# Three PSUM banks for transposed scores and two for row scores, in place of two and three

## The chip, the cores and the metric

The kernel runs on one core of one Trainium2 chip. Its time is the device time of one execution in microseconds (us); before the change the median of three runs is 297.16 us (297.03 to 297.99). Engines: PE is TensorE (PEld its weight loads), DVE is VectorE, ACT is ScalarE, POOL is GpSimd, SP issues the DMAs.

## The reference, cut to what matters

A gated cross-attention block with an int8 feed-forward product, on 16 batches. x has 112 rows of 256 per batch, the context 375 rows of 256, and there are 16 heads of 16 dimensions.

```
q, k, v = LN(x) @ Wq.T + bq, ctx @ Wq.T + bq, ctx @ Wq.T + bq      # split into 16 heads
scores  = where(mask == 0, -1e9, q k^T / 4)                        # 112 x 375 for each head
x1      = x + tanh(g_xattn) * (softmax(scores) v @ Wo.T + bo)
out     = x1 + tanh(g_ffn) * int8_product(LN(x1), rhs)             # scale of lhs by row, of rhs by column
```

## The kernel before, in words

Every score is computed twice on PE, from operands split into three bf16 parts and stacked over 96 partitions. The first time it is laid out by rows of q (112 x 375, one head at a time, tile `rows_ps`), and DVE takes the maximum of each row (`max_of_row`, line 769). The second time it is transposed (128 keys x 4 heads x 112 rows of q, tile `st_ps`), with the negated maximum coming in through three more rows of the stack; ACT takes the exponential (`exp`, line 595) into `p_t`, and PE multiplies `p_t` with v into `o_ps` (`pv`).

The order is written out by hand for each engine. Time goes in periods `t` of 12 units `u`, one batch to a period: in period t PE makes the row scores of batch t+1, the transposed scores and the product with v of batch t (a unit is four heads by one chunk of 128 keys), and smaller jobs for other batches (projections, transposes, output product) by the tables `JOBS`, `FIRST_JOBS` and `LAST_JOBS`. `ROW_HEADS = (1, 2, 1, 2, 1, 1, 1, 2, 1, 2, 1, 1)` says how many row scores stand at the head of each unit; here the 16 heads of a batch are called h0 to h15, so the units begin with h0; h1 h2; h3; h4 h5; h6; h7; h8; h9 h10; h11; h12 h13; h14; h15. On PE a unit is: its row scores (`row_scores`), one unit of transposed scores (`scores_t(n + 1)`), its jobs, and in every third unit 24 products with v. DVE takes the maxima in the same order, with its other work for the block between them.

The eight PSUM banks are shared out as follows: NR for `rows_ps`, NT for `st_ps`, one `o_ps`, and NJ = 2 that the jobs use in turn. A row score r is written into bank r % NR, so that before it PE waits until DVE is done with row r - NR (line 459); a unit n of transposed scores is written into bank n % NT, and PE waits for the exponential of unit n - NT (line 473). Each engine works its queue in order: what stands behind such a wait waits too.

At the end the two row banks 0 and 1 hold the last group's product and its transposes, and `keep_warm` puts matmuls on constants into `warm_ps` between the last steps. Names and lines below: `row_scores` 453 to 461, `scores_t` 463 to 483, `keep_warm` 530 to 534, all matmuls issued by the helper `mm` on line 365.

Of the kernel before, what the change touches and what calls it, by code (L numbers as in the profile page):

```python
# [49 lines left out]
def flamingo_gated_block(nc, x, ctx_t, mask, g_xattn, g_ffn, wq_t, bq, wo_t, bo, rhs_t, out):  # L50
    NB, S, D = x.shape
# [3 lines left out]
    H = 16  # L55
# [7 lines left out]
    UNITS = NG * KC  # L63
# [1 line left out]
    STACK = TERMS + 3  # L65
    VW = DK + 1
    O_ROWS = 32 * (G - 1) + VW
    NR, NT, NJ, NP_, NB4 = 3, 2, 2, 6, 4
    MB, NC = 4, 4
    assert NB % MB == 0 and NB % 2 == 0  # L70

    with ExitStack() as stack_:
# [3 lines left out]
        def bank(name):  # L76
            return stack_.enter_context(nc.psum_tensor(name, [P, 512], F32))

        def sem(name):
            return stack_.enter_context(nc.semaphore(name))  # L80
# [77 lines left out]
        rows_ps = [bank(f"rows_ps{i}") for i in range(NR)]  # L158
        st_ps = [bank(f"st_ps{i}") for i in range(NT)]
        o_ps = bank("o_ps")  # L160
        job_ps = [bank(f"job_ps{i}") for i in range(NJ)]
        ot_last_ps, o_last_ps, warm_ps = rows_ps


        s_wq = sem("wq_loaded")
# [31 lines left out]
        s_max = sem("row_max_ready")  # L197
        s_mpart = sem("max_parts_ready")
        s_st = sem("scores_t_ready")
        s_p = sem("p_ready")  # L200
# [155 lines left out]
        def _(pe):  # L356
# [7 lines left out]
            def mm(out_, lhs_t, rhs, start=True, stop=True):  # L364
                return nc.tensor.matmul(out_, lhs_t, rhs, start=start, stop=stop, skip_group_check=True)  # L365
# [163 lines left out]

            def keep_warm(count):  # L530
                if count:
                    pe.wait_ge(s_max, H * NB)
                for _ in range(count):
                    mm(warm_ps[:, 0:P], ones[:, :], ones[:, :])

            def period(t, masked):
                for u in range(UNITS):
                    n = UNITS * t + u
                    if has(t + 1):
                        for h in heads_in(u):  # L540
                            row_scores(t + 1, h)
                    if 0 <= n + 1 < UNITS * NB:
                        scores_t(n + 1, masked)
                    for kind, b in jobs_at(t, u):
                        bank_free(kind, b)
                        run[kind](b).then_inc(s_job[kind], 1)
                    if t == NB and u == 3:
                        last_group_transpose()
                    keep_warm(KEEP_WARM.get((t, u), 0))
                    if n == LAST_GROUP + 1:  # L550
                        for m in range(n - 1 - KC, n):
                            pv(m)
                    elif LAST_GROUP < n - 1 < UNITS * NB:
                        pv(n - 1)
                    elif 0 <= n - 1 < LAST_GROUP - 1 and (n - 1) % KC == KC - 1:
                        for m in range(n - KC, n):
                            pv(m)
# [625 lines left out]
```

## Time and profile before

| | before |
|---|---|
| median of 3 runs | 297.16 us |
| the profiled execution's own time | 295.54 us |
| its span, first to last instruction | 293.7 us |
| PE matmuls busy | 271.0 us, 92% |
| DVE busy | 232.6 us, 79% |
| ACT busy | 189.0 us, 64% |
| mean granted TensorE clock | 0.989 |

The times of the trace are us from the start of the span. "Idle before" is the time in which an engine did nothing ahead of an instruction, and the name behind it is what ended it. From about 72 us to 244 us the kernel repeats one period after another; before that the pipeline fills, and the mask is still applied by an extra matmul in each unit of transposed scores; from 244 us on the periods lack the jobs of the batches that would follow.

### The profile page before, as it was taken

To read this page: it belongs to the slowest core of one execution; us is meant where nothing else is said; L and a number is where in the kernel's file an instruction comes from. 1 tells how busy PE (TensorE), PEld (TensorE's weight loads), DVE (VectorE), ACT (ScalarE), POOL (GpSimd) and SP (SyncE) were. 2 spreads that over 40 slices of the span, in tenths; PEclk is the share of its full clock that TensorE was granted. 3 is DMA by queue.
4 is the path that set the end of the run, shared out by engine and by line. 5 is a ranking of instruction groups with operands and counts; after the bars stand their busy time and mean duration, and the time that the engine had idled before them with its cause. 6 is when DMAs were issued, how large, how long until landed. Compare 5 with 4: busy or idle time off the path is not lost.

```text
span 293.7 us, 9761 instructions
## 1 busy us (share of the span) xinstructions
PE 271.0 (92%) x3303; PEld 195.9 (67%) x3303; DVE 232.6 (79%) x799; ACT 189.0 (64%) x459; POOL 175.3 (60%) x425
## 2 busy tenths in 40 slices
PE   7596789999999999999999999999999999998882
PEld 6363465767777677777777777777676777666661
DVE  5658576877989798888889797989797988988363
ACT  8633459756667576767676766667576767576620
POOL 2566634644767675867767575767675867544241
PEclk9979999999999999999999999999999999999997
DMA  7767866950544546364454444545546343500001
GB/s 216 179 156 217 229 132 193 260 157 19 154 129 137 160 108 190 107 172 123 123 159 130 139 125 135 146 128 148 151 110 185 107 108 109 136 4 3 14 21 36
DMA packets 37538, 38.61 MB, mean 131 GB/s; under 512 B 17280, under 2 KB 35056, under 8 KB 37488
## 3 DMA queue, kind: packets, MB, share of 16 engines
q1 hardware_dynamic: 37488, 37.97, 46.8%
q8 instruction: 28, 0.46, 0.6%
q14 instruction: 22, 0.18, 0.2%
HBM read 11.57 MB, written 1.84 MB: 46 GB/s over the span
## 4 chain that ended last, share of the span: by engine, by line
PE 59%; issue 9%; DVE 7%; POOL 7%; SPq 6%; DMA 6%; ACT 5%; POOLq 0%; ACTq 0%; DVEq 0%
PE job_ps L365 19%; PE o_ps L365 11%; PE st_ps L365 11%; PE rows_ps L365 10%; SPq L290 5%; PE job_ps L378 3%; DVE masked_scores L769 3%; DMA bo_row<-bo_in 2%; DMA q_stack<-m_t 2%; ACT p_t L595 2%; ACT k_part L610 2%; PE job_ps L406 2%; DMA x_sb<-x_in 1%; POOL final L1098 1%; PE job_ps L433 1%
## 5 line engine op out<-in xcount | busy, mean ns | idle before, releaser
L769 DVE CUSTOM_DVE_ANT_0 masked_scores<-rows_ps,penalty 112x375 bf16<-112x375 f32 x256 | 131.3, 543 | 29.2 <-PE rows_ps L365 28.7
L595 ACT ACTIVATE p_t<-st_ps 128x448 f32<-128x448 f32 (+1 forms) x192 | 103.5, 542 | 38.4 <-PE st_ps L365 37.8
L365 PE MATMUL rows_ps<-k_stack,q_stack 96*112 96x375 bf16 x256 | 76.2, 338 | 2.7 <-DVE row_max L769 2.3
L365 PEld LDWEIGHTS st_ps<-q_stack,k_stack 99*128 99x128 bf16 x768 | 55.8, 99 | 27.1 <-ACT p_t L595 6.7
L365 PE MATMUL st_ps<-q_stack,k_stack 99*128 99x112 bf16 x768 | 69.4, 212 | 2.9 <-DMA q_stack<-m_t 0.8
L365 PE MATMUL job_ps<-ctx_sb,wq_sb 128*128 128x375 f32 x128 | 48.8, 505 | 1.8 <-DMA bq_sb<-bq_in 1.2
L365 PE MATMUL o_ps<-p_t,v_ones 128*17 128x112 f32 x1512 | 49.2, 261 | 0.0
L365 PEld LDWEIGHTS rows_ps<-k_stack,q_stack 96*112 96x112 bf16 x256 | 29.1, 128 | 21.1 <-issue 9.1
L365 PEld LDWEIGHTS o_ps<-p_t,v_ones 128*17 128x17 f32 x1512 | 33.0, 97 | 11.0 <-issue 6.6
L1023 POOL TENSOR_TENSOR k_part<-k_rest,k_part 128x375 bf16<-128x375 f32 x32 | 28.6, 894 | 19.5 <-DVE k_part L778 15.6
L603 ACT ACTIVATE k<-job_ps,bq_sb 128x375 f32<-128x375 f32 x32 | 18.4, 574 | 29.4 <-PE job_ps L365 29.3
L1015 POOL TENSOR_TENSOR k_rest<-k,k_part 128x375 f32<-128x375 f32 x32 | 28.0, 874 | 4.6 <-ACT k_part L610 4.4
L365 PEld LDWEIGHTS job_ps<-ctx_sb,wq_sb 128*128 128x128 f32 x128 | 22.5, 194 | 11.1 <-DMA bq_sb<-bq_in 1.4
L1073 POOL TENSOR_SCALAR var<-mv 112x1 f32<-112x1 f32 x16 | 3.4, 212 | 39.1 <-DVE mv L857 39.1
L378 PE MATMUL job_ps<-ident,k 128*128 128x128 f32 (+1 forms) x96 | 20.2, 294 | 1.2 <-ACT q L637 1.2
L769 DVE DVE_READ_ACCUMULATOR2_ANT row_max<- 112x1 f32 x256 | 20.8, 81 | 0.0
L619 ACT COPY v_ones<-job_ps 128x256 f32<-128x256 f32 (+1 forms) x48 | 17.5, 367 | 2.0 <-PE job_ps L378 1.6
L365 PE MATMUL job_ps<-y_t,wq_sb 128*128 128x112 f32 x128 | 17.6, 280 | 1.0 <-ACT y_t L628 1.0
L365 PE MATMUL job_ps<-wo_sb,attn_t 128*112 128x256 f32 x64 | 16.7, 383 | 0.1
L610 ACT CAST k_part<-k 128x375 bf16<-128x375 f32 x32 | 16.3, 509 | 0.6
L365 PEld LDWEIGHTS job_ps<-y_t,wq_sb 128*128 128x128 f32 x128 | 15.6, 192 | 1.5 <-ACT k L603 1.2
L1037 POOL TENSOR_TENSOR q_part<-q_rest,q_part 128x224 bf16<-128x224 f32 x16 | 9.8, 613 | 8.0 <-DVE q_part L784 8.0
(110 smaller groups left out, 408.1 us busy)
## 6 DMA issues: line engine op xcount, KB each, us to landing
k_stack<-k_part SPq DMA_DIRECT2D x96, 192.0 KB, 2.9
ctx_sb<-ctx_t_in SPq DMA_DIRECT2D x16, 375.0 KB, 3.5
q_stack<-q_part SPq DMA_DIRECT2D x96, 56.0 KB, 2.4
mask_sb<-mask_in SPq DMA_DIRECT2D x4, 656.2 KB, 6.7
x_sb<-x_in SPq DMA_DIRECT2D x8, 224.0 KB, 3.4
out_dram<-final SPq DMA_DIRECT2D x7, 224.0 KB, 2.6
q_stack<-m_t SPq DMA_DIRECT2D x32, 5.2 KB
wq_sb<-wq_t_in SPq DMA_DIRECT2D x1, 256.0 KB, 2.8
```

The costliest lines, as they stand in the source:

```text
L290: sp.dma_start(dst[i:TERMS:len(parts), b % NB4, :, :, :].rearrange("d h a n -> d (h a n)"), src[:, b % 2, part, :, :].rearrange("p a n -> ...
L365: return nc.tensor.matmul(out_, lhs_t, rhs, start=start, stop=stop, skip_group_check=True)
L378: ins = nc.tensor.transpose(job_bank(f"v{c}", b)[0:CHUNK[c], a * P:(a + 1) * P], k32[:, b % 2, a, c * P:c * P + CHUNK[c]], ident[:, :])
L406: ins = nc.tensor.transpose(job_bank("ot", b)[0:S, g * P:(g + 1) * P], o_t[:, g * S:(g + 1) * S], ident[:, :])
L595: nc.scalar.activation(p_t[0:CHUNK[c], n % NP_, :], st_ps[n % NT][0:CHUNK[c], 0:G * S], ACT.Exp).then_inc(s_p, 1)
L603: nc.scalar.activation(k32[:, b % 2, a, :], job_bank(f"k{a}", b)[:, 0:KEYS], ACT.Identity, bias=bq_sb[:, a:a + 1]).then_inc(s_read[f"k{a}" ...
L610: nc.scalar.copy(k_part[:, b % 2, HI, a, 0:KEYS], k32[:, b % 2, a, :]).then_inc(s_khi, 1)
L619: nc.scalar.copy(v_ones[0:n, b % 4, c, :, 0:DK].rearrange("k (a h) d -> k a h d", a=DC), job_bank(f"v{c}", b)[0:n, 0:D].rearrange("k (a d ...
L769: nc.vector.tensor_tensor_reduce(out=masked_scores[:, r % NR, :], in0=rows_ps[r % NR][0:S, 0:KEYS], in1=penalty[:, b, 0:KEYS], scale=1.0, ...
L1015: nc.gpsimd.tensor_tensor(k_rest[:, a, :], k32[:, b % 2, a, :], k_part[:, b % 2, HI, a, 0:KEYS], ALU.subtract).then_inc(s_krest, 1)
L1023: nc.gpsimd.tensor_tensor(k_part[:, b % 2, LO, a, 0:KEYS], k_rest[:, a, :], k_part[:, b % 2, MID, a, 0:KEYS], ALU.subtract).then_inc(s_klo, 1)
L1037: nc.gpsimd.tensor_tensor(q_part[:, b % 2, LO, :, :], q_rest[:, :, :], q_part[:, b % 2, MID, :, :], ALU.subtract).then_inc(s_qlo, 1)
```

## The change

NR goes from 3 to 2 and NT from 2 to 3. Since `rows_ps` has two banks only, `warm_ps` is now bank 0 of the transposed scores, and `keep_warm` waits for the last exponential instead of the last row maximum. The SBUF tile `masked_scores`, which has NR slots, loses one.

```diff
-    NR, NT, NJ, NP_, NB4 = 3, 2, 2, 6, 4
+    NR, NT, NJ, NP_, NB4 = 2, 3, 2, 6, 4
...
-        ot_last_ps, o_last_ps, warm_ps = rows_ps
+        (ot_last_ps, o_last_ps), warm_ps = rows_ps, st_ps[0]
...
             def keep_warm(count):
                 if count:
-                    pe.wait_ge(s_max, H * NB)
+                    pe.wait_ge(s_p, UNITS * NB)
                 for _ in range(count):
                     mm(warm_ps[:, 0:P], ones[:, :], ones[:, :])
```

No instruction changes its place on any engine; banks and the counts of the waits change. On PE, in the first row scores of the program (the numbers are those of the banks), this reads:

```order
 L365 MATMUL rows_ps0<-k_stack,q_stack 112x375 [waits q_stack_landed0,k_stack_landed0]
 L365 MATMUL rows_ps1<-k_stack,q_stack 112x375
-L365 MATMUL rows_ps2<-k_stack,q_stack 112x375
+L365 MATMUL rows_ps0<-k_stack,q_stack 112x375 [waits row_max_ready]
 L378 MATMUL job_ps1<-ident,k32 128x128 [waits job_k1_read]
```

The third row score takes bank 0 again and has to wait for the maximum of the first. The same holds for every row score after it, which waits for the row two back and not three back.

## Rows read from the trace of the kernel before

**Rows 1.** The page: the span, and busy time by engine.

```profile
span 293.7 us, 9761 instructions
PE 271.0 (92%) x3303; PEld 195.9 (67%) x3303; DVE 232.6 (79%) x799; ACT 189.0 (64%) x459; POOL 175.3 (60%) x425
```

**Rows 2.** Busy time by stretches: length, then PE, PEld, DVE, ACT, POOL, clock, DMA.

```profile
21.35:35.03 13.68, 8.90 (x49) 5.55 (x47) 9.85 (x38) 5.54 (x14) 8.97 (x21) 1.00 0.74 213
...
150.25:165.90 15.65, 15.55 (x203) 11.41 (x202) 13.54 (x49) 10.89 (x29) 10.82 (x27) 1.00 0.49 140
...
256.88:270.00 13.12, 12.41 (x194) 8.77 (x194) 11.95 (x48) 8.53 (x20) 5.03 (x19) 1.00 0.02 5
```

**Rows 3.** Waits over the whole run: total us, times, longest us.

```profile
DVE masked_scores L769 <- PE rows_ps L365: 28.7, 63, 2.5
...
PEld st_ps L365 <- ACT p_t L595: 7.5, 18, 0.7
PEld rows_ps L365 <- DVE row_max L769: 7.1, 22, 1.9
...
PE st_ps L365 <- ACT p_t L595: 1.2, 3, 0.5
```

**Rows 4.** Timeline at the start: start, duration, engine, what [idle before <- releaser].

```profile
24.76 0.52 DVE L769 CUSTOM_DVE_ANT_0 masked_scores<-rows_ps,penalty 112x375 bf16<-112x375 f32 x1
...
25.34 0.13 PEld L365 LDWEIGHTS rows_ps<-k_stack,q_stack 96*112 96x112 bf16 x1 [1.85 <-DVE row_max L769]
```

**Rows 5.** Timeline of one steady period, PE: the row scores h1 to h13.

```profile
135.80 0.53 PE L365 MATMUL rows_ps<-k_stack,q_stack 96*112 96x375 bf16 x2
...
136.59 0.32 PE L365 MATMUL rows_ps<-k_stack,q_stack 96*112 96x375 bf16 x1
...
137.49 0.48 PE L365 MATMUL rows_ps<-k_stack,q_stack 96*112 96x375 bf16 x2
...
139.25 0.37 PE L365 MATMUL rows_ps<-k_stack,q_stack 96*112 96x375 bf16 x1
...
140.98 0.32 PE L365 MATMUL rows_ps<-k_stack,q_stack 96*112 96x375 bf16 x1
...
141.54 0.32 PE L365 MATMUL rows_ps<-k_stack,q_stack 96*112 96x375 bf16 x1
...
142.97 0.53 PE L365 MATMUL rows_ps<-k_stack,q_stack 96*112 96x375 bf16 x2
...
143.96 0.32 PE L365 MATMUL rows_ps<-k_stack,q_stack 96*112 96x375 bf16 x1
...
144.56 0.53 PE L365 MATMUL rows_ps<-k_stack,q_stack 96*112 96x375 bf16 x2
...
145.18 0.21 PEld L365 LDWEIGHTS st_ps<-q_stack,k_stack 99*128 99x128 bf16 x4 [0.45 <-ACT p_t L595]
```

**Rows 6.** The same period, DVE: maxima h0, h1, h3, h4, h7, h9, h11; x1; h15.

```profile
135.35 0.54 DVE L769 CUSTOM_DVE_ANT_0 masked_scores<-rows_ps,penalty 112x375 bf16<-112x375 f32 x1
...
136.21 0.55 DVE L769 CUSTOM_DVE_ANT_0 masked_scores<-rows_ps,penalty 112x375 bf16<-112x375 f32 x1 [0.30 <-PE rows_ps L365]
...
137.70 0.52 DVE L769 CUSTOM_DVE_ANT_0 masked_scores<-rows_ps,penalty 112x375 bf16<-112x375 f32 x1
...
139.22 0.54 DVE L769 CUSTOM_DVE_ANT_0 masked_scores<-rows_ps,penalty 112x375 bf16<-112x375 f32 x1
...
141.81 0.54 DVE L769 CUSTOM_DVE_ANT_0 masked_scores<-rows_ps,penalty 112x375 bf16<-112x375 f32 x1
...
143.37 0.55 DVE L769 CUSTOM_DVE_ANT_0 masked_scores<-rows_ps,penalty 112x375 bf16<-112x375 f32 x1 [0.22 <-PE rows_ps L365]
...
144.71 0.54 DVE L769 CUSTOM_DVE_ANT_0 masked_scores<-rows_ps,penalty 112x375 bf16<-112x375 f32 x1
...
146.67 0.48 DVE L848 SCALAR_TENSOR_TENSOR x<-job_ps,tanh_g,x_bo 112x256 f32<-112x256 f32 x1 [0.47 <-PE job_ps L365]
...
149.35 0.55 DVE L769 CUSTOM_DVE_ANT_0 masked_scores<-rows_ps,penalty 112x375 bf16<-112x375 f32 x1 [0.66 <-PE rows_ps L365]
```

## Prediction, written before the changed kernel was run

> **What bounds the kernel now.** I read the page first, for who is busy: PE's matmuls fill 92% of the span, DVE 79%, ACT 64% [rows 1]. Then the table by stretches, to see whether that holds where the time is spent. It does, and more sharply: a steady period takes 15.65 us, in which PE is busy 15.55 and DVE 13.54 [rows 2]. There are 11 such periods, between 72 and 244 us, each within 0.3 us of that length. So PE's queue has 0.1 us of air in a period, and whatever holds it up is paid nearly in full; DVE has 2.1 us of air. Then the table of waits, for the two waits that the change touches. PE's weight loads for transposed scores wait 7.5 us for ACT's exponentials, those for row scores 7.1 us for DVE's maxima [rows 3]. But a weight load runs beside the matmul ahead of it: in matmul time the wait for ACT is 1.2 us in the whole run [rows 3]. Last, the timeline of one steady period, PE's row scores beside DVE's maxima [rows 5, 6], since what matters is by how much each row score would come too early with one bank fewer.
>
> **The third bank for transposed scores.** It takes away PE's wait for the exponential of the unit before last. The most that this can give is what PE waits now: 7.5 us by weight loads, 1.2 us by matmuls [rows 3]. The matmul figure decides, since matmuls fill the queue. In a steady period the one such wait that shows is the load at 145.18 with 0.45 us idle before it [rows 5]; it stands in the chain below, and in the steady periods it gives nothing of its own. In the last periods I put the gain at 0.6 us, between 0 and 1.2. On ACT nothing gets faster: it has 4.8 us of air in the period (15.65 less 10.89) [rows 2].
>
> **The lost bank for row scores.** Row score r may now start when the maximum of r-2 is done, not r-3. How long from the end of a maximum to PE's start: at 24.76 a maximum starts that ends at 25.28, and the load that waits for it starts at 25.34, so 0.06 us [rows 4]. From a row score to DVE: the matmul at 135.80 releases a waiting DVE at 136.21, so 0.40 us [rows 5, 6]. A row score that PE meets without a wait takes 0.32, one whose load was not hidden 0.37 [rows 5], so each hold costs 0.04 to 0.05 more than the lateness of its start; I take 0.04. I walk through the period; "late" is against the present trace, and PE carries its lateness on, because it has no air.
> - h2 (second of the pair at 135.80) needs the maximum of h0: 135.35 + 0.54 + 0.06 = 135.95, where it starts at 135.96. Nothing to 0.1 us.
> - h3 (136.59) needs the maximum of h1: 136.21 + 0.55 + 0.06 = 136.82. PE is 0.23 + 0.04 = 0.27 late.
> - h5 is the second of the pair at 137.49; a pair takes 0.16 more than a single one (0.48 against 0.32), so it starts at 137.65. It needs the maximum of h3, 137.70 + 0.52 + 0.06 = 138.28; DVE itself is not late here, since other DVE work stands ahead of that maximum. PE is 0.63 + 0.04 = 0.67 late.
> - h6 (139.25, now 139.92) needs the maximum of h4: 139.22 + 0.54 + 0.06 = 139.82. Already covered.
> - h7 and h8 (140.98 and 141.54, both 0.67 late) have their maxima ready; but now DVE must wait for them. h7 arrives at 140.98 + 0.67 + 0.36 = 142.01, where its maximum started at 141.81: DVE is 0.20 late.
> - h9 (142.97): DVE already waits for it, 0.22 us before 143.37, so DVE takes over the whole 0.67.
> - h11 (143.96, now 144.63) needs the maximum of h9: 143.37 + 0.67 + 0.55 + 0.06 = 144.65. PE is 0.69 + 0.04 = 0.73 late.
> - h13 is the second of the pair at 144.56, so 144.72. It needs the maximum of h11: 144.71 + 0.67 + 0.54 + 0.06 = 145.98, 1.26 late. The transposed scores behind it start 0.16 + 0.04 later, at 146.18. In the present trace their weight load is at 145.18, behind the wait for ACT, so that the matmuls were not packed there: they are 1.00 late, and not 1.26. This is where the wait on ACT would have gone anyway.
> - From there DVE waits for PE at x1 (0.47 us at 146.67) and at h15 (0.66 at 149.35) [rows 6], so DVE is exactly as late as PE when the next period begins, and h14 and h15 have had their banks free for long. The next period begins shifted as a whole, and pays again.
>
> So a steady period costs 1.0 us more, and 11 of them 11.0 us. Two holds make it, at h5 (0.67 in all) and at h13 (0.33 more).
>
> **The ends.** The first batch's rows (13.68 us, PE busy 8.90) [rows 2] lie in a stretch where PE has air and waits for DVE already, 1.85 us before the load at 25.34 [rows 4]. I give it 0.5 us, from 0 (hidden by the air) to 1.4 (two steady ones less their h13 hold). The two batches behind it, with the masked form, are longer and sparser: 0.8 for both, from 0 to 2.0, the steady price. The last two batches are denser on DVE than the steady ones: 11.95 of 13.12 is 91%, against 13.54 of 15.65, 87% [rows 2]. With less air DVE finishes later before each row score, so I take 1.2 each, 2.4, from 2.0 to 3.0.
>
> **The other edits.** `keep_warm` waits for the last exponential, which the product with v ahead of it in the same queue has waited for; nothing, and at worst one exponential, 0.5 us. Fewer slots of `masked_scores` cost nothing: DVE alone writes them, in order. No DMA and no instruction of SP or POOL moves.
>
> **The sum.** 11.0 + 0.5 + 0.8 + 2.4 - 0.6 = 14.1 us. Against the profiled execution, 293.7 us of span in 295.54 us, this gives 309.6. The median of the runs shown is 297.16, 1.6 above that execution, so I predict 311 us for a median (297.2 + 14.1 = 311.3, rounded down since the ends are estimates).
>
> **Rivals.**
> - Faster. The wait of the weight loads for ACT is the bubble that counts, once in a period (0.45 us at 145.18), and PE's lateness at h5 is swallowed by loads that run ahead. The price is 7.5 us less at best, 289.7; if only the matmul waits count, 1.2 less, 296.0. It decides if the maxima are done in time, and rows 5 and 6 speak against that: h3's maximum ends 0.57 us after h5 starts. The page "Perfetto Trace Analysis" of the Trainium skill (section Optimization Strategy) reads a gap that repeats on the engine that should be saturated as a possible lack of PSUM or SBUF for the next tile. The trace has such a gap before `st_ps`, and by that rule the change goes the right way; but the gap is one of weight loads, and the matmul row beside it leaves 1.2 us for the run.
> - Paid once. DVE has 2.1 us of air in a period. If it keeps its old times, the lateness is a maximum over the holds and not a sum over periods: PE gets 0.7 us late once and stays so. With the ends that is 1 to 2 us, 298.7. For it: DVE's air. Against it: three of DVE's waits are for PE itself (h9, x1, h15), so that DVE moves with PE.
> - Paid in full. Each hold costs its own shortfall against the present trace, because DVE follows PE at once after each: 0.23 (h3), 0.63 (h5), 139.82 less 139.25 = 0.57 (h6), 0.02 (h11) and 144.71 + 0.54 + 0.06 less 144.72 = 0.59 (h13), with 0.04 for each of the five 2.2 us, and 11 of these with the ends (4) give 28 us, 325. Against it: the DVE work ahead of the maxima of h3, h4 and h11 is its own and does not move. A half-way form, in which the hold at h3 (0.27) adds to the others, gives 1.3 us a period and 314.
> - No change. The banks are not what PE waits for, both waits come out as before, 297.2. Against it: 11 periods with the same shortfalls.
>
> **Chances.** The forecast in its own range of 306 to 317: 0.80 (the half-way form within it). Paid once 0.09, paid in full 0.04, faster 0.04, no change 0.03. A measurement of this kernel tells about 0.3%, 0.9 us, from no change; a tenth of "paid once" falls below that, too. Slower by more than 0.3%: 0.92; within: 0.04, which is "no change" and that part; faster: 0.04. The range for 8 in 10: 304 to 317, down to a period price of 0.5 us (5.5 + 1.7 for the ends), up to 1.5 (16.5 + 3.1).
>
> **What would show it.** In the profile after, the steady period is 16.6 us and PE's busy time in it unchanged; PE waits for `row_max` above all twice in a period, before h5 and before h13, by 0.3 to 0.7 us each, and DVE's maxima take as long as before; the wait for `p_t` before `st_ps` has gone from the steady periods; DVE waits longer for `rows_ps` (28.7 us now, some 11 us more between these waits and that for x1). If the steady period stays at 15.7 us with waits for `row_max` in it, "paid once" holds; if it is 17.5 or more, holds add; if PE waits for something other than `row_max`, my walk is wrong even where the time is right.

## The result, and the profile after

| | before | after |
|---|---|---|
| median | 297.58 us (4 runs, 297.03 to 299.11) | 312.05 us (4 runs, 310.03 to 313.01) |
| ratio to before | | 1.0515, 95% interval 1.0467 to 1.0564 |
| the profiled execution | 295.54 us, span 293.7 | 311.85 us, span 310.1 |
| one steady period | 15.64 us most often, 15.69 in the mean of 11 | 16.64 us |

The medians are of all executions, while each ratio, here and below, compares only those in the faster of the two states in which a kernel runs, and so is not quite the quotient of the medians.

The change makes the kernel 14.5 us slower by the medians, where 14.1 was forecast (311 us). Between the two profiled executions the span grows by 16.3 us; the last part says where. The page of the changed kernel begins as follows; the lines answer to [rows 1].

```profile
span 310.1 us, 9761 instructions
## 1 busy us (share of the span) xinstructions
PE 281.5 (91%) x3303; PEld 197.9 (64%) x3303; DVE 238.1 (77%) x799; ACT 190.5 (61%) x459; POOL 173.6 (56%) x425
```

No instruction was added, and yet PE's matmuls are shown 10.5 us busier. The row scores make most of that: together they were busy 76.2 us before and are 85.0 now. About half of these 8.8 us is that a row score whose start was held back takes 0.37 us and not 0.32 (the mean of the 256 goes from 338 to 355 ns, which is 4.4 us). The other half is that the two row scores of a pair overlapped (x2 in 0.48 or 0.53 us, [rows 5]) and no longer do when the second is held. Busy time of PE is not work here.

The table of waits of the whole run, answering to [rows 3] (total us, times, longest us):

```profile
ACT p_t L595 <- PE st_ps L365: 44.9, 49, 2.3
...
DVE masked_scores L769 <- PE rows_ps L365: 35.7, 68, 1.7
PEld rows_ps L365 <- DVE row_max L769: 30.3, 67, 2.3
...
PE rows_ps L365 <- DVE row_max L769: 13.6, 34, 2.1
DVE x L848 <- PE job_ps L365: 11.3, 16, 0.9
```

The kernel before has these lines in the same table, beside those of [rows 3]:

```profile
ACT p_t L595 <- PE st_ps L365: 37.8, 35, 1.9
...
DVE x L848 <- PE job_ps L365: 7.8, 15, 1.4
...
PE rows_ps L365 <- DVE row_max L769: 2.3, 3, 1.6
```

PE's weight loads wait 30.3 us for DVE's maxima, where they waited 7.1, and its matmuls 13.6, where they waited 2.3. ACT, which got the third bank, waits longer than before, 44.9 us against 37.8: it is fed by a PE that comes later (with two and two banks, below, it waits 44.4 us). PE's wait for `p_t` is not among the longer ones of this table any more.

The timeline of one steady period of the changed kernel: PE's row scores h0, h3, h5 and h13, DVE's maxima of h1, h3, h9 and h11, and x1. It answers to [rows 5, 6], whose period begins 8.14 us earlier (134.55 there, 142.69 here).

```profile
142.69 0.13 PEld L365 LDWEIGHTS rows_ps<-k_stack,q_stack 96*112 96x112 bf16 x1
...
144.35 0.55 DVE L769 CUSTOM_DVE_ANT_0 masked_scores<-rows_ps,penalty 112x375 bf16<-112x375 f32 x1 [0.31 <-PE rows_ps L365]
...
144.96 0.13 PEld L365 LDWEIGHTS rows_ps<-k_stack,q_stack 96*112 96x112 bf16 x1 [0.30 <-DVE row_max L769]
...
145.84 0.52 DVE L769 CUSTOM_DVE_ANT_0 masked_scores<-rows_ps,penalty 112x375 bf16<-112x375 f32 x1
...
146.43 0.37 PE L365 MATMUL rows_ps<-k_stack,q_stack 96*112 96x375 bf16 x1 [0.22 <-DVE row_max L769]
...
152.19 0.55 DVE L769 CUSTOM_DVE_ANT_0 masked_scores<-rows_ps,penalty 112x375 bf16<-112x375 f32 x1 [0.58 <-PE rows_ps L365]
...
153.53 0.54 DVE L769 CUSTOM_DVE_ANT_0 masked_scores<-rows_ps,penalty 112x375 bf16<-112x375 f32 x1
...
154.13 0.37 PE L365 MATMUL rows_ps<-k_stack,q_stack 96*112 96x375 bf16 x1 [0.32 <-DVE row_max L769]
...
155.81 0.48 DVE L848 SCALAR_TENSOR_TENSOR x<-job_ps,tanh_g,x_bo 112x256 f32<-112x256 f32 x1 [0.71 <-PE job_ps L365]
```

h3 starts at 144.96, right behind the maximum of h1 that ends at 144.90. h5 starts at 146.43, behind the maximum of h3 (145.84 + 0.52 = 146.36), and h13 at 154.13, behind that of h11 (154.07). At h5 the maximum of h3 stands at the same place in the period as before (137.70 + 8.14 = 145.84): DVE is on time, and PE still has to wait, because the bank it wants is that of the row only two back. From h9 on (maximum at 152.19, 0.58 us idle before it) DVE waits for PE, and by x1 at 155.81 it is 1.00 us late (146.67 + 8.14 = 154.81).

### The profile page after: what moved, and what is told of

The parts are those of the page before. It is cut to its first block, busy times and chain, and to the rows that moved or that the text cites. A ratio compares the mean times of both kernels' runs of the same rounds, so it can differ in the third digit from the quotient of the medians.

```text
span 310.1 us, 9761 instructions
## 1 busy us (share of the span) xinstructions
PE 281.5 (91%) x3303; PEld 197.9 (64%) x3303; DVE 238.1 (77%) x799; ACT 190.5 (61%) x459; POOL 173.6 (56%) x425
## 3 DMA queue, kind: packets, MB, share of 16 engines
HBM read 11.57 MB, written 1.84 MB: 43 GB/s over the span
## 4 chain that ended last, share of the span: by engine, by line
PE 57%; DVE 17%; issue 10%; DMA 6%; SPq 4%; POOL 3%; ACT 1%; POOLq 0%; DVEq 0%; ACTq 0%
PE job_ps L365 20%; PE rows_ps L365 12%; PE o_ps L365 12%; DVE masked_scores L769 10%; PE st_ps L365 8%; DMA bo_row<-bo_in 2%; DMA mask_sb<-mask_in 2%; DVE ffn L897 2%; PE job_ps L406 2%; SPq L290 2%; PE job_ps L378 2%; DVE stats L788 2%; DMA x_sb<-x_in 1%; DVE row_max L769 1%; PE job_ps L433 1%
## 5 line engine op out<-in xcount | busy, mean ns | idle before, releaser
L769 DVE CUSTOM_DVE_ANT_0 masked_scores<-rows_ps,penalty 112x375 bf16<-112x375 f32 x256 | 134.2, 544 | 37.3 <-PE rows_ps L365 35.7
L595 ACT ACTIVATE p_t<-st_ps 128x448 f32<-128x448 f32 (+1 forms) x192 | 103.1, 542 | 45.1 <-PE st_ps L365 44.9
L365 PE MATMUL rows_ps<-k_stack,q_stack 96*112 96x375 bf16 x256 | 85.0, 355 | 15.4 <-DVE row_max L769 13.6
L365 PEld LDWEIGHTS st_ps<-q_stack,k_stack 99*128 99x128 bf16 x768 | 59.8, 102 | 19.7 <-issue 4.5
L365 PEld LDWEIGHTS rows_ps<-k_stack,q_stack 96*112 96x112 bf16 x256 | 31.7, 129 | 48.1 <-DVE row_max L769 30.3
L1015 POOL TENSOR_TENSOR k_rest<-k,k_part 128x375 f32<-128x375 f32 x32 | 27.9, 872 | 10.6 <-ACT k_part L610 10.5
L619 ACT COPY v_ones<-job_ps 128x256 f32<-128x256 f32 (+1 forms) x48 | 17.5, 366 | 6.8 <-PE job_ps L378 6.4
L610 ACT CAST k_part<-k 128x375 bf16<-128x375 f32 x32 | 16.3, 509 | 0.6
L848 DVE SCALAR_TENSOR_TENSOR x<-job_ps,tanh_g,x_bo 112x256 f32<-112x256 f32 x16 | 7.7, 484 | 11.3 <-PE job_ps L365 11.3
```

What stands on the lines that cost most here:

```text
L595: nc.scalar.activation(p_t[0:CHUNK[c], n % NP_, :], st_ps[n % NT][0:CHUNK[c], 0:G * S], ACT.Exp).then_inc(s_p, 1)
L610: nc.scalar.copy(k_part[:, b % 2, HI, a, 0:KEYS], k32[:, b % 2, a, :]).then_inc(s_khi, 1)
L619: nc.scalar.copy(v_ones[0:n, b % 4, c, :, 0:DK].rearrange("k (a h) d -> k a h d", a=DC), job_bank(f"v{c}", b)[0:n, 0:D].rearrange("k (a d ...
L769: nc.vector.tensor_tensor_reduce(out=masked_scores[:, r % NR, :], in0=rows_ps[r % NR][0:S, 0:KEYS], in1=penalty[:, b, 0:KEYS], scale=1.0, ...
L848: nc.vector.scalar_tensor_tensor(out=x1[:, b % 2, :], in0=job_bank("wo", b)[0:S, 0:D], scalar=tanh_g[:, 0:1], in1=x_bo[:, b % 6, :], op0=A ...
L1015: nc.gpsimd.tensor_tensor(k_rest[:, a, :], k32[:, b % 2, a, :], k_part[:, b % 2, HI, a, 0:KEYS], ALU.subtract).then_inc(s_krest, 1)
```

## Experiments

Where no other base is named, each is the changed kernel with one more edit. Steady periods are read between the first row scores of successive batches.

### The two and two split: is the third transposed-score bank worth anything?

```diff
-    NR, NT, NJ, NP_, NB4 = 2, 3, 2, 6, 4
+    NR, NT, NJ, NP_, NB4 = 2, 2, 2, 6, 4
```

> Two banks for row scores and two for transposed scores, one bank unused. My theory (the third transposed-score bank is worth nothing once row scores have two): steady period 16.6 us as in the changed kernel, 311 to 313 us. Rival (the third bank gives back the 0.45 us load wait in every period, and hides part of the loss): steady period 17.0 or more, 316 us or more.

Measured: 311.54 us (310.58 to 313.11), ratio to before 1.0521 (1.0447 to 1.0595). The steady period is 16.64 us, as in the changed kernel. Busy time in two of its periods (length, PE, PEld, DVE, ACT, POOL, clock, DMA):

```profile
139.08:155.71 16.63, 16.03 (x203) 11.35 (x201) 13.87 (x49) 11.07 (x29) 10.83 (x27) 1.00 0.46 131
155.71:172.35 16.64, 16.04 (x203) 11.36 (x202) 13.93 (x49) 11.08 (x29) 10.88 (x27) 1.00 0.48 132
```

So the whole steady loss belongs to the bank taken from the row scores, and the bank given to the transposed scores changes nothing there. It acts in two other places. In the batch behind the first (row scores of batch 1) the kernel before has a wait that the third bank takes away:

```profile
46.49 0.36 PE L365 MATMUL st_ps<-ident_bf,penalty 112*128 112x448 bf16 x1 [0.44 <-ACT p_t L595]
```

That batch takes 17.8 us with two banks for transposed scores, whether the row scores have three (the kernel before) or two, and 17.5 in the changed kernel. The larger gain lies after the last row score. From there to the first matmul of the last group's product it is 10.39 us with two banks (282.82 to 293.21), and in the changed kernel 9.84 (286.28 to 296.12):

```profile
282.82 0.33 PE L365 MATMUL rows_ps<-k_stack,q_stack 96*112 96x375 bf16 x1
...
293.21 0.37 PE L365 MATMUL rows_ps<-p_t,v_ones 128*17 128x112 f32 x8
```

```profile
286.28 0.33 PE L365 MATMUL rows_ps<-k_stack,q_stack 96*112 96x375 bf16 x1
...
296.12 0.47 PE L365 MATMUL rows_ps<-p_t,v_ones 128*17 128x112 f32 x12
```

### Half the maximum: is it DVE's release that PE waits for?

```diff
-                    out=masked_scores[:, r % NR, :], in0=rows_ps[r % NR][0:S, 0:KEYS],
-                    in1=penalty[:, b, 0:KEYS], scale=1.0, scalar=LOWEST, op0=ALU.add, op1=ALU.max,
+                    out=masked_scores[:, r % NR, 0:KEYS // 2], in0=rows_ps[r % NR][0:S, 0:KEYS // 2],
+                    in1=penalty[:, b, 0:KEYS // 2], scale=1.0, scalar=LOWEST, op0=ALU.add, op1=ALU.max,
```

> The changed kernel, but each row maximum reads only the first 187 of the 375 keys; the other half of the keys is left out of the maximum. That takes about 0.2 us from each of the 256 DVE maxima and nothing from PE. Theory (PE waits for DVE's release of the bank two rows back): the holds at h5 and h13 shrink or go, steady period 15.7 to 16.0 us, 297 to 303 us. Rival (the loss comes from PE or from the banks themselves): 311 us as before.

Measured: 296.93 us (10 runs, 295.33 to 299.56), ratio to before 1.0012 (0.9966 to 1.0059). A maximum takes 353 ns, not 548 (medians), and the steady period 15.7 to 15.8 us. The control has the same edit on the kernel before:

> Control: the kernel before (three banks for row scores, two for transposed ones) with the maxima over 187 of the 375 keys; the other half is left out of the maximum. Theory (with three row banks DVE does not hold PE): steady period 15.6 to 15.7 us, 295 to 297.5 us. Rival (the shorter maxima speed up any kernel, so that the run of the changed kernel with them shows nothing of banks): 1 us a period less, 285 us.

Measured: 296.36 us (10 runs), ratio 1.0008 (0.9966 to 1.005). First a period of the changed kernel with half maxima, then one of the kernel before with them (columns as above):

```profile
151.44:167.26 15.82, 15.72 (x203) 11.39 (x201) 11.36 (x49) 10.89 (x29) 10.87 (x27) 1.00 0.49 138
```

```profile
121.77:137.41 15.64, 15.54 (x203) 11.40 (x201) 11.27 (x49) 10.88 (x29) 10.87 (x27) 1.00 0.52 140
```

Taking 2.3 to 2.5 us of DVE work from a period is worth nothing with three row banks (15.64 stays) and 0.8 us with two. The third row bank covered the time that DVE spends between a row score and the end of its maximum.

### Moving DVE's own steps: where is each hold made?

First one step, then two, then three, each a line in DVE's program for a period. No work is left out.

```diff
-                    if u == 1 and has(t + 3):
+                    if u == 2 and has(t + 3):
                         x_statistics(t + 3)
```

> The changed kernel with one DVE step moved: the statistics of x (0.6 us) stand behind the maximum of h3 and no longer ahead of it. Theory (each hold is set by DVE's own work ahead of a maximum): the hold before h5 goes, the one before h13 remains and grows; steady period 16.2 us, 306 to 308 us. Rival (DVE's total work decides, not where it stands): 16.6 us and 312 us.

Measured: 308.61 us (307.15 to 308.91), ratio 1.0424 (1.0363 to 1.0485). The median lies just above the expected range, and the forecast of the period missed: 16.42 to 16.57 us (one of 16.91), not 16.2. Nor did the hold before h13 grow: 0.56 us by the load and 0.32 by the matmul, as in the changed kernel. DVE's and PE's timeline in a steady period says why.

```profile
143.45 0.42 DVE L788 BATCH_NORM_STATS2 stats<-x_sb 112x6 f32<-112x256 f32 x1
143.91 0.18 DVE L792 BATCH_NORM_AGGREGATE mv<-stats 112x2 f32<-112x6 f32 x1
144.01 0.41 DVE L884 TENSOR_SCALAR q_low<-centred,to_int 112x256 f32<-112x256 f32 x1
144.45 0.58 DVE L888 TENSOR_SCALAR q_round<-q_low 112x256 f32<-112x256 f32 x1
144.95 0.54 DVE L769 CUSTOM_DVE_ANT_0 masked_scores<-rows_ps,penalty 112x375 bf16<-112x375 f32 x1
```

```profile
145.55 0.13 PEld L365 LDWEIGHTS rows_ps<-k_stack,q_stack 96*112 96x112 bf16 x1 [0.49 <-DVE row_max L769]
```

The hold before h5 has gone, but the statistics now stand together with the rounding ahead of the maximum of h4, which ends at 145.49, and h6 waits for that. The work that is moved out of one gap fills the next; I had looked at the gap that it left only.

Two steps moved (the second is the scaling of the int8 product, behind the maximum of h11):

```diff
-                    if u == 7 and has(t - 2):
+                    if u == (8 if t < NB + 1 else 7) and has(t - 2):
                         ffn_scale(t - 2)
```

> The changed kernel with two DVE steps moved: the statistics of x behind the maximum of h3, and the scaling of the int8 product (0.48 us) behind the maximum of h11. Theory: both large holds go, steady period 15.9 to 16.1 us, 302 to 305 us; a new wait of PE's xt job for the scaling's bank is possible, 0.1 to 0.3 us a period. Rival (total DVE work decides): 312 us.

Measured: 304.67 us (302.6 to 308.23), ratio 1.0285 (1.0191 to 1.038), steady period 16.15 to 16.31. The median is within the expected range, the period above its own (15.9 to 16.1): the hold before h6 (0.50 us by the load) remains, and the one before h13 shrinks from 0.56 to 0.24 us. Three steps moved, the rounding also:

```diff
-                    if u == 2 and has(t - 2):
+                    if u == (3 if t < NB else 2) and has(t - 2):
                         round_rows(t - 2)
```

> The changed kernel with three DVE steps moved: the statistics of x behind the maximum of h3, the rounding of the int8 rows (1.1 us) behind the maxima of h4 and h5, the scaling of the int8 product behind the maximum of h11. In the run with two steps moved, PE was still held 0.24 us before h6 (for the maximum of h4, which stood behind the statistics and the rounding). Theory: that hold goes as well; steady period 16.0 to 16.1 us, 300 to 302.5 us. Rival (some fixed price of two row banks, 0.6 us a period, whatever DVE's order): 16.25 us as with two steps moved, 304 us.

Measured: 299.91 us (298.9 to 301.03), ratio 1.0126 (1.0061 to 1.0191), steady period 15.94, both a little below what was expected. The period and PE's waits for the maxima over the whole run:

```profile
136.37:152.30 15.93, 15.86 (x203) 11.40 (x201) 13.47 (x49) 11.03 (x29) 10.85 (x27) 1.00 0.49 137
```

```profile
PEld rows_ps L365 <- DVE row_max L769: 16.4, 56, 0.9
...
PE rows_ps L365 <- DVE row_max L769: 3.1, 8, 0.6
```

Two row banks with the same work on every engine give 16.64 or 15.94 us a period, by DVE's order alone. So the price of two row banks is not fixed: 0.7 of the 1.0 us was made by three pieces of DVE's work (five instructions: two for the statistics, two for the rounding, one for the scaling) that stand ahead of a maximum. What is left is 0.3 us, and most of it is the hold at h3 of 0.30 us by the load: against the kernel before, counted from the start of the period, PE is 0.22 us late at h3, 0.24 at h6 and h9, and DVE 0.29 at x1. At h3 two banks and a chain of release, matmul and maximum meet without other work. The new order was not run on the kernel before; PE has 0.1 us of air in a period there (15.65 less 15.55), and by my estimate it could gain no more than that.

### One bank for the transposed scores: what that wait costs when it does bind

The kernel before with NT = 1 (three row banks stay, one bank unused).

```diff
-    NR, NT, NJ, NP_, NB4 = 3, 2, 2, 6, 4
+    NR, NT, NJ, NP_, NB4 = 3, 1, 2, 6, 4
```

> Three banks for row scores, one for transposed scores, one unused. This puts the wait on ACT's exponential on the path in every unit: the loop of matmuls 0.36, exponential 0.54 and two releases of about 0.05 is 1.05 us, and ACT's own other work lies in it. Theory: 2.5 to 4 us more in a steady period than before, 335 to 355 us, with PE waiting for p_t and hardly for row_max. Rival (ACT is never near the path, so its buffers don't matter): under 305 us.

Measured: 359.4 us (357.53 to 362.06), ratio 1.2112 (1.2006 to 1.2219), steady period 18.99 us: 3.35 more, as expected, while the whole is above the expected range. In its trace the span grows by 65.1 us. The eleven steady periods make 39.3 of them (two of them take 20.6 us). The rest lies outside: 10.2 us in the first three batches, 6.4 in the last two, and 9.4 behind the last row score, a stretch of 34.4 us with 17 of them at half clock (1.2 GHz) behind PE's waits for the exponential. PE's waits:

```profile
PEld st_ps L365 <- ACT p_t L595: 72.9, 109, 1.4
...
PE st_ps L365 <- ACT p_t L595: 43.6, 85, 1.1
```

These go from 7.5 and 1.2 to 72.9 and 43.6 us. The step from one bank to two saves 3.3 us a period, the one from two to three nothing: two banks are enough in this kernel's steady periods, where ACT has one exponential in 1.3 us.

### The warming edit by itself

The kernel before with the new place and wait of the warming matmuls.

```diff
-        ot_last_ps, o_last_ps, warm_ps = rows_ps
+        (ot_last_ps, o_last_ps), warm_ps = rows_ps[:2], st_ps[0]
...
-                    pe.wait_ge(s_max, H * NB)
+                    pe.wait_ge(s_p, UNITS * NB)
```

> The kernel before with the second edit alone: the warming matmuls go to bank 0 of the transposed scores and wait for the last exponential; banks stay three and two. Theory: no difference, 296.7 to 298.5 us. Rival (the warming edit delays the end): 0.5 us or more slower, seen after the last row score.

Measured: 296.7 us (10 runs, 294.45 to 300.75), ratio 1.0005 (0.9957 to 1.0053). It does nothing that can be measured.

### The first batches: the mask load

In the changed kernel's trace the third batch (row scores of batch 2) took 22.97 us, against 18.83 before. The timeline of DVE at its start, and the stretch:

```profile
54.95 1.35 DVE L806 TENSOR_SCALAR penalty<-mask_sb 112x1500 bf16<-112x1500 int32 x1 [2.27 <-DMA mask_sb<-mask_in]
...
53.17:76.14 22.97, 20.57 (x219) 13.92 (x218) 15.24 (x50) 11.18 (x28) 9.03 (x20) 0.93 0.50 124
```

Behind DVE's wait PE waits 1.84 us for the maximum of h0 (ahead of the row score h2, at 56.82), and then the clock is at half of its full level, 1.2 and not 2.4 GHz, for 3.4 us; hence the mean of 0.93. The mask load was issued at 49.0 and not at 48.4, which is 4.2 us ahead of the batch's first row score and not 4.5. Three runs look at this.

> The changed kernel once more, for the batches at the start: in its first trace the third batch took 22.97 us, of which DVE's wait for the mask load was 2.27 us and half clock 3.4 us. Theory: this part varies from run to run (the wait was 1.2 us with two and two banks and 2.8 us with the statistics moved), so that the third batch takes 20 to 23 us and the rest of the trace repeats: steady period 16.64 us. Rival: 22.97 us again, a fixed price of the change. 310 to 313 us.

Measured: 310.23 us (307.67 to 312.01), ratio 1.0481 (1.0408 to 1.0555); the steady period repeats, 16.63 to 16.64. The same stretch in its trace, and a steady period:

```profile
52.10:72.18 20.08, 19.10 (x219) 12.93 (x217) 14.84 (x50) 11.02 (x28) 9.74 (x20) 1.00 0.53 137
138.72:155.35 16.63, 16.04 (x203) 11.35 (x201) 13.86 (x49) 11.08 (x29) 10.81 (x27) 1.00 0.47 131
```

DVE waits 1.25 us for the load here, the clock stays up, and the batch takes 20.08 us. The load was again issued 4.2 us ahead of the batch, but DVE could go on 4.93 us after the issue, where it was 5.95 in the first trace: the load itself took 1.0 us less. So of the 4.1 us, 1.25 are the change's usual price, and 2.9 were this one execution's.

```diff
-        MASK_LOADS = {(-1): (1,), 0: (2, 3)}
+        MASK_LOADS = {(-1): (1, 2), 0: (3,)}
```

> The changed kernel with the third of four mask loads issued one period earlier. In the changed kernel's trace DVE waits 2.27 us for this load in front of the maxima of h1 and h2 of batch 2, PE waits 1.84 us behind it, and the clock is at half for 3.4 us just after; that batch takes 22.97 us against 18.83. Theory: this wait goes, batch 2 takes 19 to 20 us, 308 to 309.5 us. Rival (the ramp loses its time elsewhere, for instance in the row bank itself): 311 us or more.

Measured: 308.64 us (307.9 to 309.28), ratio 1.0438 (1.038 to 1.0495); the wait is gone and the batch takes 19.69 us. Against the repeat of the changed kernel (310.23, with a spread of 4 us) the gain in the median can't be told from none; what the trace shows is 0.4 us in the batch. The control, the same line in the kernel before:

> The kernel before with the same earlier mask load, as the control: with three banks DVE's wait of 0.76 us for it was covered. Theory: within 1 us of the kernel before, 296.5 to 298.5 us. Rival (the mask load costs it too): 1 to 2 us faster.

Measured: 298.0 us (10 runs, 295.37 to 300.66), ratio 1.0052 (1.0011 to 1.0094), so slightly slower. There the batch before (row scores of batch 1) takes 19.32 us and not 17.80, with a wait that the trace of the kernel before does not have in that batch:

```profile
PEld st_ps L365 <- DMA q_stack<-m_t: 1.8, 1, 1.8
```

The small transfer of the maxima came late in that trace; that it stood behind the larger mask load is what I suppose, and no run was made of it.

### A version with the gain and without the loss

The third bank paid mostly behind the last row score. There the third row bank lies idle. So: the kernel before, and the transposed scores of the last batch take that bank from their third unit on.

```diff
+        TAIL = UNITS * (NB - 1) + 2
+
+        def st_tile(n):
+            return st_ps[n % NT] if n < TAIL else (st_ps + rows_ps[2:])[n % (NT + 1)]
...
+                if n == TAIL:
+                    pe.wait_ge(s_max, H * NB)
                 if n >= NT:
-                    pe.wait_ge(s_p, n - NT + 1)
-                tile = st_ps[n % NT]
+                    pe.wait_ge(s_p, n - NT + (0 if n >= TAIL else 1))
+                tile = st_tile(n)
...
-                nc.scalar.activation(p_t[0:CHUNK[c], n % NP_, :], st_ps[n % NT][0:CHUNK[c], 0:G * S],
+                nc.scalar.activation(p_t[0:CHUNK[c], n % NP_, :], st_tile(n)[0:CHUNK[c], 0:G * S],
```

> A version meant to keep the gain without the loss: three row banks and two transposed-score banks as before, but once the last row score is done, the transposed scores (from the third unit of the last batch on) take the third row bank as their third. The warming matmuls go to bank 0 of the transposed scores. Theory: steady period 15.65 us; the stretch from the last row score to the last group's product, 10.46 us before, becomes 9.9 as in the changed kernel; 0.5 us less in all, 0.2%, at the edge of what is measured. Rival (that gain came from something else): 10.46 us stays.

Measured: 295.28 us (12 runs, 294.05 to 296.75) against 296.87 for the kernel before on the same chip, ratio 0.9963 (0.9932 to 0.9994). The last row score and the first matmul of the last group's product:

```profile
269.11 0.33 PE L369 MATMUL rows_ps<-k_stack,q_stack 96*112 96x375 bf16 x1
...
278.98 0.57 PE L369 MATMUL rows_ps<-p_t,v_ones 128*17 128x112 f32 x16
```

And in the kernel before:

```profile
268.69 0.33 PE L365 MATMUL rows_ps<-k_stack,q_stack 96*112 96x375 bf16 x1
...
279.11 0.38 PE L365 MATMUL rows_ps<-p_t,v_ones 128*17 128x112 f32 x8
```

So it is 9.87 us in the new version and 10.42 in the kernel before. The stretch is 0.55 us shorter, which is 0.2% of the run and the whole of what the third bank gave behind the last row score. The ratio says 0.4%, with an interval that just leaves out no change (0.1 to 0.7%). It has the lowest median of this study; that these 0.55 us are all that makes it so isn't shown.

## Why the prediction was right, and where it was not

- **Where the loss is made.** Right, and shown by four runs: the two and two split has all of it in the steady periods, half maxima take nearly all of it away in the changed kernel and nothing in the kernel before, and DVE's order sets its size. "Paid once" fell: 11 periods of 16.63 to 16.64 us. "Paid in full" and its half-way form fell as well: h5 is 0.64 us late with the lateness of h3 in it, and not on top.
- **The walk through the period.** h3 was to start 0.23 us late and did (144.96 against 136.59 + 8.14 = 144.73); h5 0.63, measured 0.64 (146.43 against 145.79); h13 1.26, measured 1.27 (154.13 against 152.86); x1 1.00, measured 1.00; the period 1.0, measured 0.99 against the usual 15.65 (the period walked through was itself 15.70). The step that a held row score's lateness is carried on by PE until DVE waits for PE held as well.
- **The third transposed-score bank.** 0.6 us, all at the end; measured 0.55 in the stretch behind the last row score, and nothing in the steady periods. The 0.3 us in batch 1 was not foreseen.
- **The ends.** The sum came out in part by luck. This is the span by stretches in us: first the kernel before, then what is added in the two traces of the changed kernel, then what was forecast to be added:

  | | before | after | after, repeated | forecast |
  |---|---|---|---|---|
  | up to the first row score | 21.35 | -0.4 | +0.4 | 0 |
  | first batch | 13.68 | +1.0 | -0.8 | +0.5 |
  | the two behind it | 36.64 | +3.8 | +1.0 | +0.8 |
  | 11 steady periods | 172.6 | +10.4 | +10.4 | +11.0 |
  | the last two | 24.44 | +2.7 | +2.7 | +2.4 |
  | behind the last row score | 25.05 | -1.3 | -1.4 | -0.6 |
  | span | 293.7 | +16.3 | +12.1 | +14.1 |

  The steady periods, the last two batches and the 0.55 us of the third bank make 12.5 us in both traces, where 12.8 was forecast. The rest was put at 1.3 and measures +3.8 and -0.4, so that 14.5 by the medians comes nearer to the forecast than these terms do. The price of the first batch isn't shown: with three row banks and two for transposed scores it takes 12.5 to 14.0 us in four traces, with two row banks and whole maxima 12.7 to 15.4 in seven, and in the first trace TensorE was at 1.2 GHz for 6.8 us of it, in the repeat for none. In the two batches behind it the step missed a second price of the lost bank: DVE's wait for a mask load was hidden from PE by the third row bank (0.76 us before, and PE did not wait there) and is not hidden by two. The steady part was 0.6 too high, since I had multiplied 1.0 us by 11, though some periods of the kernel before are longer than 15.65 (15.95 and 15.78 in that trace), and those do not grow by the full 1.0. Behind the last row score 0.7 to 0.9 us of the change lie after the last group's product, where traces of kernels with the same banks differ by as much.
- **What the profile after would show.** One point failed: PE's busy time in a period was to stay, and it rose from 15.55 to 16.04 us. Half of the period's growth is booked as busy: h3, h11 and the second of each held pair are shown 0.05 us longer, and the pairs h4 h5 and h12 h13 no longer overlap, 0.16 us each; the idle times before the held matmuls add up to 0.60 us (0.06 at h3, 0.22 at h5, 0.32 at h13), not 1.0. "Waits twice in a period" needed h3 as a third, smaller place (0.30 us by the load).
- **DVE's longer waits** were put at 11 us for `rows_ps` and x1 together: 35.7 + 11.3 against 28.7 + 7.8, 10.5.
- **The rule on repeated gaps.** The changed kernel has the gap before `st_ps` removed and is slower. The rule of the Trainium skill ("Perfetto Trace Analysis", section Optimization Strategy) says that such a gap can mean a lack of space; here it was one of weight loads (0.45 us in a period, of which 0.1 showed between matmuls), and the bank was taken from a tile that the same engine needed more.

## What to carry to other kernels

What a bank was worth here was set by how long its consumer is away on other work, against the time that the producer takes to come round to it; so count for each instruction of the producer how early it would come with one buffer fewer, before moving a buffer. Where producer and consumer wait for each other within a period, as here, the lateness is paid again in each one, and a few instructions moved in the consumer's order can be worth most of the buffer (0.7 of 1.0 us). A buffer that serves one stage only can be lent to another for the time when that stage is over.

## What was not expected of the hardware

- Half of a wait of PE can appear as busy time: of 1.0 us a period, 0.49 are in the busy column and 0.5 in idle time. The table of waits gave 13.6 us for the matmuls and 30.3 for the loads, and neither is the loss.
- The clock: in the two traces in which DVE waited longest for the mask load (2.27 us, and 2.8 with the statistics moved) TensorE was at 1.2 GHz for 3.4 us, from 58.0 and from 56.3 us on, behind PE's own waits of 1.84 and 2.00 us; with DVE waiting 0.7 to 1.7 us at the same place, in nine other traces, where PE waits 0.9 us at most, it stayed at 2.4. Those two batches took 22.97 and 23.09 us, the others of two row banks 19.7 to 20.2. Whether the clock or the wait makes the larger part of these 3 us was not separated.
